# A fused DCT, convolution and attention kernel: half-strip GELUs, sums and squares in another order, on other engines

## The edit

In the list of ScalarE the GELU of the first half strip moves from behind the first query and key copies to ahead of the last c1 copy, and the GELU of the second half from the period's end to behind the first turn. VectorE runs the ninth tap of the second half before the norms. On GpSimd both halves of queries and keys are squared (ScalarE's Square goes), and the sums `add_x` and `add_p` change places: `add_p` of the second rows between the squares, both `add_x` ahead of `add_p` of the first rows. The ring gets one unused place between the inverse DCT and the values, so that the tiles behind it take the next bank. The loads of constants and weights at the phase's start are spread over the queues of SyncE, GpSimd and ScalarE, the first rows are loaded ahead of them, and TensorE waits for each set where it first needs it.

```diff
@@ -50,9 +50,9 @@
         ("r", 2), ("r", 3), ("c1", 2), ("c1", 3), ("c1", 4),
         ("qk", 0), ("qk", 1), ("c2", 2), ("qk", 2), ("qk", 3), ("c2", 3), ("qk", 4), ("qk", 5), ("qk", 6), ("qk", 7),
         ("t", 0), ("t", 1), ("t", 2), ("t", 3), ("idct", 0), ("idct", 1), ("idct", 2), ("idct", 3),
-        ("v", 0), ("v", 1), ("v", 2), ("v", 3), ("c2", 0), ("c2", 1)]
+        ("unused", 0), ("v", 0), ("v", 1), ("v", 2), ("v", 3), ("c2", 0), ("c2", 1)]
 LAG = {"dct": 0, "c1": 0, "qk": 0, "v": 0, "r": 1, ("c2", 0): 1, ("c2", 1): 1, ("c2", 2): 2, ("c2", 3): 2,
-       "t": 3, "idct": 3}
+       "t": 3, "idct": 3, "unused": 2 * LAST}
 RING_LAG = [LAG[tile] if tile in LAG else LAG[tile[0]] for tile in RING]
 RING_POS = {tile: n for n, tile in enumerate(RING)}
 RING_BANKS = 3
@@ -319,9 +319,11 @@
         zt = sb("zt", [P, 2, K, P])
         out = sb("out", [P, 2, 2, K, C])
 
+        dct_loaded = sem("dct_loaded")
         consts_loaded = sem("consts_loaded")
         wts_zeroed = sem("wts_zeroed")
         weights_loaded = sem("weights_loaded")
+        small_loaded = sem("small_loaded")
         h1_zeroed = sem("h1_zeroed")
         y_loaded = sem("y_loaded")
         coef_loaded = sem("coef_loaded")
@@ -355,8 +357,8 @@
         z_step = sem("z_step")
         z_stored = sem("z_stored")
 
-        CONSTS = 8
-        WEIGHTS = 2 * (3 + 2 + 1 + 2 + HEADS)
+        CONSTS = 7
+        WEIGHTS, SMALL = 2 * (3 + 2 + 1), 2 * (2 + HEADS)
 
         tiles_in = [sum(0 <= m - lag < LAST for m in range(n) for lag in RING_LAG) for n in range(LAST + 3)]
 
@@ -409,23 +411,6 @@
         with nc.Block() as block:
             @block.sync
             def _(sp):
-                for dst, src in ((ident, w["ident"]), (block_ones, w["block_ones"]), (ones16, w["ones16"]),
-                                 (eye16, w["eye16"]), (side, w["side"]), (head_side, w["head_side"]), 
-                                 (dct_w, w["dct_w"]), (idct_w, w["idct_w"])):
-                    sp.dma_start(dst[:], src).then_inc(consts_loaded, 16)
-                sp.wait_ge(wts_zeroed, 1)
-                for half in range(2):
-                    r = slice(half * C, (half + 1) * C)
-                    for i, name in enumerate(("c1a", "c2", "wv")):
-                        sp.dma_start(wts[r, i, r], w[name]).then_inc(weights_loaded, 16)
-                    for i, name in enumerate(("wq", "wk")):
-                        sp.dma_start(wqk[r, i, :], w[name]).then_inc(weights_loaded, 16)
-                    sp.dma_start(wp[r, :], w["proj"]).then_inc(weights_loaded, 16)
-                    sp.dma_start(tap_w[r, :], w["taps"]).then_inc(weights_loaded, 16)
-                    sp.dma_start(bias[r, :], w["proj_b"].rearrange("(c n) -> c n", n=1)).then_inc(weights_loaded, 16)
-                    for h in range(HEADS):
-                        sp.dma_start(rescale[half * C + h * DH:half * C + (h + 1) * DH, :],
-                                     w["rescale"][h:h + 1].partition_broadcast(DH)).then_inc(weights_loaded, 16)
                 z_view = z_dram.rearrange("b q (g h) n c -> b q g n h c", g=2)
 
                 def strip_of(n, ahead):
@@ -468,6 +453,9 @@
                         store_z(n)
 
                 load_y(0, 0)
+                for dst, src in ((idct_w, w["idct_w"]), (ident, w["ident"]), (ones16, w["ones16"]), (eye16, w["eye16"]),
+                                 (head_side, w["head_side"])):
+                    sp.dma_start(dst[:], src).then_inc(consts_loaded, 16)
                 for n in range(LAST + 3):
                     period(n)
                 sp.wait_ge(z_stored, LAST * 64)
@@ -475,6 +463,14 @@
             @block.gpsimd
             def _(pool):
                 nc.gpsimd.memset(wts[:], 0.0).then_inc(wts_zeroed, 1)
+                pool.wait_ge(wts_zeroed, 1)
+                for half in range(2):
+                    r = slice(half * C, (half + 1) * C)
+                    for i, name in enumerate(("c1a", "c2", "wv")):
+                        pool.dma_start(wts[r, i, r], w[name]).then_inc(weights_loaded, 16)
+                    for i, name in enumerate(("wq", "wk")):
+                        pool.dma_start(wqk[r, i, :], w[name]).then_inc(weights_loaded, 16)
+                    pool.dma_start(wp[r, :], w["proj"]).then_inc(weights_loaded, 16)
 
                 def add_x(n, i):
 
@@ -493,9 +489,10 @@
 
                 def square(n, j):
 
-                    part = qk[:, 4 * j:4 * j + 4, 1, :]
-                    pool.wait_ge(ring_emptied, tile_done(n, "qk", 2 * j + 1))
-                    nc.gpsimd.tensor_tensor(sq[:, 4 * j:4 * j + 4, 1, :], part, part, ALU.mult).then_inc(squared, 1)
+                    for h in range(2):
+                        part = qk[:, 4 * j:4 * j + 4, h, :]
+                        pool.wait_ge(ring_emptied, tile_done(n, "qk", 2 * j + h))
+                        nc.gpsimd.tensor_tensor(sq[:, 4 * j:4 * j + 4, h, :], part, part, ALU.mult).then_inc(squared, 1)
 
                 def spread_rk(n):
                     wait(pool, rnorm_ready, n, 1, 1)
@@ -516,15 +513,20 @@
 
                 def period(n):
                     if live(n, 0):
-                        for j in range(4):
-                            square(n, j)
-                        spread_rk(n)
+                        square(n, 0)
+                        square(n, 1)
                     if live(n, 2):
                         add_p(n, 1, 2)
+                    if live(n, 0):
+                        square(n, 2)
+                        square(n, 3)
                     if live(n, 1):
                         add_x(n, 0)
+                    if live(n, 0):
+                        spread_rk(n)
+                    if live(n, 1):
+                        add_x(n, 1)
                         add_p(n, 0, 1)
-                        add_x(n, 1)
                     if live(n, 2):
                         pool.wait_ge(coef_loaded, (n - 2) // B * 32 + 32)
                         for q in range(4):
@@ -535,8 +537,17 @@
 
             @block.scalar
             def _(act):
+                act.dma_start(dct_w[:], w["dct_w"]).then_inc(dct_loaded, 16)
+                act.dma_start(block_ones[:], w["block_ones"]).then_inc(consts_loaded, 16)
+                act.dma_start(side[:], w["side"]).then_inc(consts_loaded, 16)
+                for half in range(2):
+                    r = slice(half * C, (half + 1) * C)
+                    act.dma_start(tap_w[r, :], w["taps"]).then_inc(small_loaded, 16)
+                    act.dma_start(bias[r, :], w["proj_b"].rearrange("(c n) -> c n", n=1)).then_inc(small_loaded, 16)
+                    for h in range(HEADS):
+                        act.dma_start(rescale[half * C + h * DH:half * C + (h + 1) * DH, :],
+                                      w["rescale"][h:h + 1].partition_broadcast(DH)).then_inc(small_loaded, 16)
                 act.wait_ge(h1_zeroed, 2)
-                act.wait_ge(h1_zeroed, 3)
 
                 def empty(n, out_ap, in_ap, func, *tile):
                     act.wait_ge(ring_full, tile_done(n, *tile))
@@ -570,12 +581,8 @@
                     for h in range(2):
                         bank = ring_bank("qk", 2 * j + h).rearrange("p (t c) -> p t c", t=4)
                         act.wait_ge(ring_full, tile_done(n, "qk", 2 * j + h))
-                        copied = nc.scalar.activation(qk[:, 4 * j:4 * j + 4, h, :], bank, ACT.Identity)
-                        if h:
-                            copied.then_inc(ring_emptied, 1)
-                        else:
-                            nc.scalar.activation(sq[:, 4 * j:4 * j + 4, h, :], bank, ACT.Square
-                                                 ).then_inc(ring_emptied, 1)
+                        nc.scalar.activation(qk[:, 4 * j:4 * j + 4, h, :], bank, ACT.Identity
+                                             ).then_inc(ring_emptied, 1)
 
                 def conv_gelu(n, i):
                     if not live(n, 1):
@@ -600,6 +607,8 @@
                 def left_scores(n):
                     if not live(n, 0):
                         return
+                    if n == 0:
+                        act.wait_ge(h1_zeroed, 3)
                     wait(act, s_full, n, 1, 1)
                     nc.scalar.activation(left_s[:], scores[:, :, 0:DH], ACT.Identity, scale=side_scale[:, 0:1]
                                          ).then_inc(left_s_ready, 1)
@@ -648,15 +657,16 @@
                     rows_out(n, 3)
                     first_conv(n, 2)
                     first_conv(n, 3)
+                    conv_gelu(n, 0)
                     first_conv(n, 4)
                     q_and_k(n, 0)
-                    conv_gelu(n, 0)
                     c2(n, 2, 2)
                     q_and_k(n, 1)
                     c2(n, 3, 2)
                     q_and_k(n, 2)
                     q_and_k(n, 3)
                     turn(n, 0)
+                    conv_gelu(n, 1)
                     turn(n, 1)
                     root(n)
```

(16 more changed lines are left out.)

## The computation

```python
x_tri = blocks of 8x8 of x_dct                          # 1024 blocks of 64 positions x 64 channels
q = _l2norm(split(x_tri @ Wq)); k = _l2norm(split(x_tri @ Wk)); v = split(x_tri @ Wv)   # norm over positions
attn = softmax(einsum('bnhdm,bnhem->bnhde', q, k) * rescale)      # 4 heads, 16x16 each
x_low = (attn @ v) @ proj_w + proj_b
h1 = gelu(conv1x1(x_dct, c1a_w))
h1 = gelu(depthwise3x3(h1, c1b_w))
x_conv = h1 + x_dct
x_high = gelu(conv1x1(x_conv, c2_w)) + x_conv
x_out = coef * x_low + (1.0 - coef) * x_high + x_dct
```

## The kernel as it stood

| | |
|---|---|
| median of 3 runs | 4105.1 us (4100.31 to 4105.36) |
| the profiled execution: time, span | 4103.01 us, 4101.2 us |
| busy: PE, DVE, ACT, POOL | 3558.2, 2845.5, 2160.5, 1614.5 us |
| mean granted TensorE clock | 0.935 |
| first DCT matmul of the mix phase | 582.91 us |

### One profiled run, no edit

How to read it: one execution, slowest core, us unless ns; L and a number is a source line. 1 busy time by engine, 2 the same in 40 slices (tenths; PEclk the granted TensorE clock), 3 DMA queues, 4 the chain that set the end, 5 groups by cost and what they waited for, 6 DMA issues and landing times. The chain is left out here.

```text
span 4101.2 us, 120304 instructions
## 1 busy us (share of the span) xinstructions
PE 3558.2 (87%) x53552; PEld 2201.8 (54%) x53552; DVE 2845.5 (69%) x3190; ACT 2160.5 (53%) x3470; POOL 1614.5 (39%) x1157
## 2 busy tenths in 40 slices
PE   4899868889898888998888988988989898599998
PEld 2444435666566665665666666655666566333333
DVE  6676427777777777767777776767777777456666
ACT  0111125666666666666666666666666666333332
POOL 1000002555555555555555555555555565500000
PEclk9999977999999999989999999989899999799999
DMA  7787431222223223222222222222222221199999
GB/s 275 255 305 259 153 104 38 61 59 51 67 50 70 59 59 70 50 59 59 62 64 52 67 55 67 49 59 59 68 59 52 69 61 46 45 391 404 404 404 361
DMA packets 764316, 512.58 MB, mean 125 GB/s; under 512 B 612144, under 2 KB 614320, under 8 KB 761776
## 3 DMA queue, kind: packets, MB, share of 16 engines
q1 hardware_dynamic: 711600, 370.89, 30.6%
q0 software_dynamic: 17408, 67.11, 4.8%
q10 hardware_dynamic: 34816, 67.12, 4.2%
HBM read 303.19 MB, written 201.85 MB: 123 GB/s over the span
## 5 line engine op out<-in xcount | busy, mean ns | idle before, releaser
L693 DVE SCALAR_TENSOR_TENSOR psum<-m_h,m_tap_w,psum 128x1024 f32<-128x1024 f32 x1024 | 1315.5, 1285 | 33.8
L492 POOL TENSOR_TENSOR m_hi<-m_hi,m_xc 128x1024 f32<-128x1024 f32 x128 | 301.5, 2356 | 586.3 <-ACT m_hi L543 586.3
L809 PE MATMUL psum<-m_dct_w,m_y_st 128*128 128x128 f32 x2560 | 331.9, 287 | 230.5 <-ACT m_xd L543 121.7
L1055 PE MATMUL psum<-i_z_sb,i_idct_h 128*128 128x512 f32 x1024 | 456.4, 600 | 57.7 <-DMA i_z_sb<-z_dram 57.7
L498 POOL TENSOR_TENSOR m_sq<-m_qk 128x512 f32<-128x512 f32 x256 | 266.0, 1039 | 602.2 <-ACT m_qk L573 602.2
L809 PEld LDWEIGHTS psum<-m_dct_w,m_y_st 128*128 128x128 f32 x2560 | 308.0, 198 | 294.3 <-issue 160.8
L267 PE MATMUL psum<-f_x_sb,f_dct_s 128*128 128x512 f32 x1024 | 450.4, 603 | 0.0
L697 DVE TENSOR_SCALAR psum<-m_h,m_tap_w 128x1024 f32<-128x1024 f32 x128 | 164.8, 1287 | 371.9 <-ACT m_xc L586 371.9
L573 ACT ACTIVATE m_qk<-psum 128x512 f32<-128x512 f32 x512 | 307.8, 601 | 188.8 <-PE psum L830 188.8
L830 PEld LDWEIGHTS psum<-m_wqk,m_xd 64*128 64x128 f32 x4096 | 268.1, 198 | 208.2 <-ACT m_qk L573 138.5
L1055 PEld LDWEIGHTS psum<-i_z_sb,i_idct_h 128*128 128x128 f32 x1024 | 190.4, 190 | 323.6 <-issue 321.0
(11 more groups left out here) (83 smaller groups left out, 5410.6 us busy)
## 6 DMA issues: line engine op xcount, KB each, us to landing
m_y_st<-y_dram SPq DMA_DIRECT2D x256, 320.0 KB, 4.6
f_x_sb<-x POOLq DMA_DIRECT2D x64, 1024.0 KB, 9.2
y_dram<-f_y_sb SPq DMA_DIRECT2D x128, 512.0 KB, 5.0
z_dram<-m_out SPq DMA_DIRECT2D x256, 256.0 KB, 3.8
i_z_sb<-z_dram SPq DMA_DIRECT2D x256, 256.0 KB, 10.5
i_x_sb<-x SPq DMA_DIRECT2D x128, 512.0 KB, 12.8
result<-i_o_sb ACTq DMA_DIRECT2D x128, 512.0 KB, 7.6
m_coef<-coef SPq DMA_DIRECT2D x32, 512.0 KB, 6.3
```

Source lines behind the costliest of these rows:

```text
L492: nc.gpsimd.tensor_tensor(part, part, xc[:, rows], ALU.add).then_inc(u_done, 1)
L693: nc.vector.scalar_tensor_tensor(out=conv_acc, in0=rows, scalar=tap_w[:, t:t + 1], in1=conv_acc, op0=ALU.mult, op1=ALU.add).then_inc(tap_s ...
L809: last = nc.tensor.matmul(bank[:, m * W + q:(m + 1) * W:2], y_st[:, q, row].rearrange("p g c -> p (g c)"), dct_w[:, q, :], start=True, sto ...
L1055: last = nc.tensor.matmul(psum[:, 2 * (n % 4) + q, :], idct_h[:, k, m * P:(m + 1) * P], z_sb[:, slot, k, q, :], start=(k == 0), stop=(k == 1))
```

## On the chip

Run time went down by 0.76%.

The changed kernel took 4068.6 us at the median (4065.07 to 4077.1, 4 runs) against 4105.2 us before (4100.31 to 4113.22): a ratio of 0.9924, 95% interval 0.9901 to 0.9947. It is faster by 37 us by the medians, by 22 to 41 us by the interval, where 90 us were forecast.

What follows compares the result with a forecast made beforehand. No engine is full in the mix phase; a loop through in-order engines bounds each 45.5 us period. Savings of 77 us in 64 periods and 13 us at the start sum to 90 us: 4105 - 90 = 4015 us, range 3930 to 4095.

Steps and rivals of the forecast that it cites:

- early GELU: Mix phase, ScalarE: first GELU ahead of the last c1 copy and query and key copies makes those wait for nine taps.
- The 3.2 us of waits at a period's head: TensorE in the mix phase: waits of first DCT tile (1.3 us) and fifth (1.9 us) go, 3.2 us per period.
- An estimated 1.2 us per period is left of them: Mix phase: most of the 3.2 us saved is given back to new waits, leaving 1.2 us saved per period.
- nine taps ahead of the GELU: Mix phase: c1, query and key copies wait about 9 x 1.28 = 11.6 us after VectorE's last work of the period before.
- a queue of squares: GpSimd, mix phase: 2.1 us of squares before norms may be summed; eight squares and a sum, 10.7 us, until last norms.
- 64 x 1.2 = 77 us: Whole mix phase: 1.2 us saved in each of 64 full periods gives 77 us.
- 13 us at the phase's start: Mix phase's start: TensorE waited 30.9 us for first rows behind 32 small loads; spreading them over three queues saves 13 us.
- The rival, a queue of squares that makes TensorE wait longer than the 3.2 us saved: Mix phase: TensorE's wait exceeds the saving by, say, 1 us per period; 51 us lost, 4156 us; chance of slower 0.18.
- VectorE's waits for the GELUs: Mix phase: VectorE loses most of its 5.8 us per period waiting for half-strip GELUs, not alone the loop's end.

## Review

### Why the prediction was right in direction and wrong in size

**The main cause.** The forecast gave no term to TensorE's granted clock (the share of its 2.4 GHz that it was given), and the change lowered it. At the full clock the new order shortens a period from 43.56 us to 41.92 us, by 1.6 us. (The shorter period is seen only with extra matmuls in TensorE's waits; at a granted clock of 0.92 such a period takes 44.44 us and one of the changed kernel 44.39 us, so the two are alike.) But in the middle of the phase the mean clock went from 0.94 to 0.88, from 5.5 to 10.9 us per period at 1.2 GHz, and the mean period fell by 0.36 us only. The new order puts short waits of TensorE ahead of and into the stretch of norms, scores and turns: 1.90, 0.42 and 0.70 us in the commonest period. In 26 of 61 periods the clock fell right behind the first of them; it did so in no period before, in none with this wait filled by extra matmuls whose result is thrown away, and in none with the early GELU, which makes this wait, moved back. With all three waits filled, and nothing else touched, the clock rose to 0.96, the mean period fell to 43.98 us, and the kernel took 3975 us instead of 4069 us.

**The 3.2 us of waits at a period's head go: right.** The first and fifth DCT tile waited 3.2 us in all before; 0.3 us is left. The unused ring place and the earlier sums did what they were meant to do.

**An estimated 1.2 us per period is left of them: right at a given clock.** At 0.92 the period fell from 45.42 to 44.39 us, by 1.0 us; at the full clock by 1.6 us. The bounds that the forecast used, nine taps ahead of the GELU and a queue of squares, are the waits that came.

**64 x 1.2 = 77 us: the step that failed.** The sum left TensorE's clock as it was in the trace before. It was not a constant: periods of before already ran from 43.6 us at 1.00 to 50 us at 0.86, so the clock was worth several times the gain. The excess of the mean period over one at the full clock was 45.66 - 43.56 = 2.1 us before and, with the 41.92 us of the filled kernel, 45.30 - 41.92 = 3.4 us after. Of the 1.64 us gained at the full clock 1.28 us were lost so, and 0.36 us were left, 23 us in 63 periods. The order alone, with the old loads, took 0.9979 of the time before (0.9962 to 0.9997), some 9 us; by traces and runs it lies between 1 and 23 us.

In the changed kernel no period of the mix phase had a mean clock above 0.92, so the clock fell and rose again in each. The Trainium skill (TensorE: Matmul & The Clock Gate, A second HAM failure mode: psum-queue depth-cycling) says that frequent short idles between groups of matmuls make the clock swing between its two levels. The runs here agree in part: filling three waits of 0.4 to 1.9 us took the mean clock from 0.88 to 0.96, but the kernel before has later falls with no wait right ahead of them.

**13 us at the phase's start: right in kind, too small.** The first matmul came 17.3 us earlier and the end of the first period 18.2 us, or 15.9 us with the loads alone. With the loads alone moved the kernel took 0.9936 of the time before (0.9910 to 0.9961), 16 to 37 us less. The start is half or more of the measured gain, so the direction that was forecast owes as much to it as to the order.

**The rival, a queue of squares that makes TensorE wait longer than the 3.2 us saved: wrong in its form.** The squares made TensorE wait 0.42 + 0.70 = 1.1 us in the commonest period. But filling these two short waits, on top of the first, was worth 70 us, three times as much as filling the 1.9 us wait had been (24 us). And with half of the squares back on ScalarE the kernel took 4144 us, 75 us more, as its clock fell to 0.86.

**The early GELU was under-weighted.** With the first GELU put back behind the first query and key copies the kernel took 4010 us, 59 us less, at a clock of 0.89: a ratio of 0.978, some 90 us below the kernel before, which is what was forecast for the whole. So a second way to the forecast gain is shorter waits at the lower clock. TensorE does not wait for that GELU itself, but for the c1 copy that stands behind it in ScalarE's list. VectorE's waits for the GELUs fell from 128.5 to 24.0 us in 1000 us, but its wait for TensorE's sums of norms rose from 26.2 to 110.1 us: as the forecast said, they were not the end of the loop, and the new wait is on the engine that is.

Left open: why the clock falls behind the long wait in some periods and not in others, and why the later falls come in the kernel before and with all waits filled. Extra matmuls where TensorE does not wait, and filled waits in the kernel before, were not run.

### What to carry to other kernels

Before multiplying a saving by the number of periods, look at the granted clock per period: if equal periods differ by microseconds at different clocks, the saving has to be sized at equal clock, and the clock after the change is a term of its own. A move that takes a wait off one engine and sets a shorter one on TensorE, between small matmuls, can cost clock besides the wait's length. Where TensorE must wait there anyhow, putting matmuls into the wait is a test of the clock: it leaves the wait's time spent, and here it was worth 94 us.

### What the runs showed of the hardware that was not expected

Extra matmuls made the kernel faster: two of 512 columns per period in one wait gave 24 us in all, and filling waits of 0.42 and 0.70 us besides gave 70 us more. The kernel with half of the squares back on ScalarE has periods of 42.5 us at a clock of 0.96, where the kernel before, past its first period, has none under 43.5 us at any clock, and was the slowest on the whole (4144 us), since 37 of its 63 periods ran at 0.82 or less.

The same wait of 1.9 us ahead of the same matmuls was followed by a fall of the clock in 26 of 61 periods of one kernel and in 40 of 61 of another, and never when it was filled.
